# Buffers and earlier loads of their own for the weights of the last expert step, in memory that attention has left

**Profiler page.** One profiled execution on the slowest core, in us unless ns is written; L12 is line 12 of the kernel. 1 busy time (PEld: TensorE's weight loads), 2 busy tenths in 40 slices (PEclk: granted clock), 3 DMA queues, 4 the chain that ended last, 5 costly groups with the idle time before them and its releaser, 6 DMA issues.

```text
span 393.3 us, 9350 instructions
## 1 busy us (share of the span) xinstructions
PE 352.2 (90%) x3068; PEld 225.3 (57%) x3068; DVE 191.6 (49%) x567; ACT 172.9 (44%) x472; POOL 159.5 (41%) x271
## 2 busy tenths in 40 slices
PE   2778788999999999998999999979998999999780
PEld 1556466777777777776776888424443434444330
DVE  2479899967967949767742852112121212111110
ACT  1258979665665565756641311312333232332310
POOL 5354656433522623422221021333656464656411
PEclk9989999999999999999999999989999999999987
DMA  8330102020069300000014999384558696314940
GB/s 239 145 85 3 44 0 72 0 72 2 27 231 408 125 0 27 27 26 3 27 55 168 397 273 363 114 343 147 184 163 287 223 350 209 106 41 159 380 197 20
DMA packets 23326, 56.47 MB, mean 144 GB/s; under 512 B 7275, under 2 KB 14461, under 8 KB 19968
## 3 DMA queue, kind: packets, MB, share of 16 engines
q1 hardware_dynamic: 16704, 48.59, 34.6%
q0 software_dynamic: 2880, 6.31, 5.0%
q10 hardware_dynamic: 3712, 1.22, 1.3%
HBM read 149.94 MB, written 6.82 MB: 399 GB/s over the span
## 4 chain that ended last, share of the span: by engine, by line
PE 30%; issue 27%; POOL 16%; DVE 13%; ACT 5%; DMA 5%; POOLq 1%; DVEq 0%; ACTq 0%
PE ps L651 8%; POOL xs L504 5%; POOL attT L512 5%; PE ps L657 5%; PE ps L578 4%; PE ps L593 3%; DMA rows<-score 3%; POOL pool_carrier L493 3%; POOL out L519 2%; PE ps L632 2%; DVE arena L1127 2%; PE ps L603 2%; ACT arena L935 2%; DVE den L1136 2%; DMA mask_in<-mask 2%
## 5 line engine op out<-in xcount | busy, mean ns | idle before, releaser
L451 POOL TENSOR_TENSOR arena<-arena,rden 128x308 f32<-128x308 f32 x64 | 44.7, 699 | 95.0 <-DVE rden L1140 94.3
L935 ACT ACTIVATE arena<-arena,negtop 128x77 f32<-128x77 f32 x256 | 70.6, 350 | 19.2 <-DVE negtop L1132 19.2
L1356 DVE TENSOR_TENSOR act_g<-act_g,ps 128x512 f32<-128x512 f32 x20 | 13.8, 688 | 90.9 <-PE ps L862 90.9
L493 POOL TENSOR_TENSOR pool_carrier<-neghalf 1x1 f32<-1x1 f32 x60 | 11.0, 183 | 81.2 <-DVE qT L1363 48.3
L603 PE MATMUL ps<-ident,arena 128*77 128x128 f32 x256 | 40.4, 284 | 2.1 <-ACT arena L943 2.1
L862 PE MATMUL ps<-own,qT 128*32 128x512 f32 x320 | 37.9, 615 | 4.4 <-DMA own<-w_experts 3.5
L862 PE MATMUL ps<-arena,qT 128*32 128x512 f32 x320 | 38.1, 617 | 3.8 <-DMA arena<-w_experts 3.6
L651 PE MATMUL ps<-xn2T,w_gu 128*128 (+1 forms) x160 | 39.5, 390 | 0.6 <-ACT xn2T L948 0.6
L603 PEld LDWEIGHTS ps<-ident,arena 128*77 128x77 f32 x256 | 30.0, 150 | 10.6 <-issue 6.7
L651 PEld LDWEIGHTS ps<-xn2T,w_gu 128*128 128x128 f32 x160 | 28.8, 189 | 10.0 <-issue 5.9
L1035 ACT ACTIVATE qT<-ps 128x256 f32<-128x256 f32 x20 | 7.7, 383 | 59.5 <-PE ps L851 59.5
(11 more groups left out here) (149 smaller groups left out, 579.2 us busy)
## 6 DMA issues: line engine op xcount, KB each, us to landing
own<-w_experts SPq DMA_DIRECT2D x44, 1024.0 KB
arena<-w_experts SPq DMA_DIRECT2D x44, 1024.0 KB
own<-w_experts SPq DMA_DIRECT2D x44, 512.0 KB
arena<-w_experts SPq DMA_DIRECT2D x44, 512.0 KB
arena<-x SPq DMA_DIRECT2D x8, 256.0 KB, 3.1
rows<-xn_now SPq DMA_DIRECT2D x7, 256.0 KB, 2.7
base<-x SPq DMA_DIRECT2D x5, 256.0 KB, 2.1
arena<-w_qkvoT SPq DMA_DIRECT2D x4, 256.0 KB, 5.2
```

What stands on the lines that cost most here:

```text
L451: pool.tensor_tensor(prob[k][:, :, :], prob[k][:, :, :], rden[k][:, :].rearrange("p (h o) -> p h o", o=1).to_broadcast([P, HU, K]), ALU.mu ...
L493: pool.tensor_tensor(pool_carrier[:, i:i + 1], neghalf[0:1, 0:1], neghalf[0:1, 0:1], ALU.add).then_inc(parted[i], 1)
L935: ins = act.activation(prob[k][:, h, :], prob[k][:, h, :], ACT.Exp, bias=negtop[k][:, h:h + 1])
```

**Timings so far.**

| step | 8 | 9 | 10 | 11 | 12 | 13 | 14 to 17 | 18 | 19 |
|---|---|---|---|---|---|---|---|---|---|
| lanes with a new expert | 2 | 0 | 1 | 2 | 0 | 1 | 0 | 1 | 3 |

**Computes.**

```python
x = x + attention(layernorm(x), ctx, mask)            # x (8, 256, 256), ctx (8, 77, 256), 16 heads
h = layernorm(x).reshape(2048, 256)
logits = h @ w_router.T                               # (2048, 16)
mask = one_hot(top_k(logits, 1))                      # one expert for each token
scores = sigmoid(logits) * mask
masked_inputs = scores.T[:, :, None] * h[None]
gate, up = split(einsum('eth,ehf->etf', masked_inputs, gate_up_proj), 2)   # 256 -> 2 x 512
expert_out = einsum('etf,efh->eth', up * silu(gate), down_proj)            # 512 -> 256
shared = silu(h @ w_gate.T) * (h @ w_up.T) @ w_down.T
out = x + shared + expert_out.sum(0)
```

**Patch.** Step 19 gets weight buffers of its own. Gate-up parts go to the two halves of `xn2T`, to `w_gu`, and to a new buffer `more_gu` (128 x 2048); down parts go to four quarters of `x1`. SP loads them lane by lane, `load_last(0)` to `load_last(3)`, behind `down_again(13)` to `down_again(16)`, both parts of a lane together. These loads have no condition: four lanes are loaded whole (6.29 MB), where before the three new ones were (4.72 MB). The conditional loads of step 19 (`gate_up_again(19)`, `down_again(19)`) are gone, and the gate-up and down products of step 19 wait for `last_gu_in` and `last_d_in` and read the new buffers.

```diff
--- before.py
+++ after.py
@@ -193,6 +193,9 @@
         w_egu = [own[c][:, 0:gu_w] for c in range(NG)] + [arena[:, c * gu_w:(c + 1) * gu_w] for c in range(NG)]
         w_ed = [own[c][:, gu_w:gu_w + d_w] for c in range(NG)] + [
             arena[:, NG * gu_w + c * d_w:NG * gu_w + (c + 1) * d_w] for c in range(NG)]
+        more_gu = sb("more_gu", [P, gu_w])
+        last_gu = [xn2T[:, 0, :], xn2T[:, 1, :], w_gu[:, :, :].rearrange("p c n -> p (c n)"), more_gu[:, :]]
+        last_d = [x1[:, NTT // 4 * c:NTT // 4 * (c + 1), :].rearrange("p t d -> p (t d)") for c in range(NG)]
         xs = [sb(f"xs{s}", [P, D + 1]) for s in range(2)]
 
         logitT = qT[0][:, :, :].rearrange("p c n -> p (c n)")
@@ -231,6 +234,7 @@
         early_psum, early_tanh, early_gated, early_h, early_down, early_added = (sem(n) for n in (
             "early_psum", "early_tanh", "early_gated", "early_h", "early_down", "early_added"))
         score_ready = sem("score_ready")
+        last_gu_in, last_d_in = sem("last_gu_in"), sem("last_d_in")
         gu_in = [sem(f"gu_in{a}") for a in range(SETS)]
         d_in = [sem(f"d_in{a}") for a in range(SETS)]
         xs_in = [sem(f"xs_in{s}") for s in range(2)]
@@ -358,12 +362,25 @@
                 sp.wait_ge(ed_psum, i - SETS + 1)
                 load_down(i % SETS, experts)
 
+            def load_last(c):
+
+                at, new = end[c]
+                if c == 0:
+                    sp.wait_ge(gu_psum, 4 * R)
+                    sp.wait_ge(base_stored, 16 * B)
+                sp.dma_start(last_gu[c], weights_of(at)[:, 0:gu_w]).then_inc(last_gu_in, 16)
+                sp.dma_start(last_d[c], weights_of(at)[:, gu_w:gu_w + d_w]).then_inc(last_d_in, 16)
+
             now = gate_up_again(SETS)
             for i in range(SETS, NSTEP - 1):
-                then = gate_up_again(i + 1)
+                if i == NSTEP - 7:
+                    end = wanted(SETS - 1, TPS - 1)
+                if i + 1 < NSTEP - 1:
+                    then = gate_up_again(i + 1)
                 down_again(i, now)
+                if 0 <= i - (NSTEP - 7) < NG:
+                    load_last(i - (NSTEP - 7))
                 now = then
-            down_again(NSTEP - 1, now)
 
 
         @block.gpsimd
@@ -853,14 +870,19 @@
 
             def expert_gate_up(i, a, u):
 
-                pe.wait_ge(gu_in[a], 16 * NG * (u + 2))
+                if isinstance(i, int) and i == NSTEP - 1:
+                    homes = last_gu
+                    pe.wait_ge(last_gu_in, 16 * NG)
+                else:
+                    homes = w_egu[a * NG:(a + 1) * NG]
+                    pe.wait_ge(gu_in[a], 16 * NG * (u + 2))
                 pe.wait_ge(xsT_out, i + 1)
                 for part, bank, done in ((0, bank_eg, egate_psum), (1, bank_eu, egu_psum)):
                     for k in range(DC):
                         for c in range(NG):
                             col = k * 2 * FF + part * FF
                             mm = pe.matmul(ps[c * TS:(c + 1) * TS, bank, 0:FF], xsT[:, k, c * TS:(c + 1) * TS],
-                                           w_egu[a * NG + c][:, col:col + FF], start=(k == 0), stop=(k == DC - 1))
+                                           homes[c][:, col:col + FF], start=(k == 0), stop=(k == DC - 1))
                     mm.then_inc(done, 1)
 
             def transpose_hidden(i):
@@ -871,14 +893,19 @@
 
             def expert_down(i, a, u, first2):
 
-                pe.wait_ge(d_in[a], 16 * NG * (u + 2))
+                if isinstance(i, int) and i == NSTEP - 1:
+                    homes = last_d
+                    pe.wait_ge(last_d_in, 16 * NG)
+                else:
+                    homes = w_ed[a * NG:(a + 1) * NG]
+                    pe.wait_ge(d_in[a], 16 * NG * (u + 2))
                 pe.wait_ge(ehT_out, i + 1)
                 if not first2:
                     pe.wait_ge(ys_ready, i - 1)
                 for k in range(FC):
                     for c in range(NG):
                         mm = pe.matmul(ps[c * TS:(c + 1) * TS, bank_d[a], 0:D], hT_e[:, k, c * TS:(c + 1) * TS],
-                                       w_ed[a * NG + c][:, k * D:(k + 1) * D], start=(k == 0), stop=(k == FC - 1))
+                                       homes[c][:, k * D:(k + 1) * D], start=(k == 0), stop=(k == FC - 1))
                 mm.then_inc(ed_psum, 1)
 
             transpose_rows(0, 0)
```

**Estimate beforehand.** PE was taken to bound the expert steps, except step 19, which waits for weights. 2.63 + 1.66 + 0.05 = 4.34 us off the 393.05 us median gives 388.7, stated as 389.0; range 386.0 to 392.5, median 387.0 to 391.0.

**Outcome.** Run time went down by 0.58%.

The changed kernel took 389.89 us in the median of 20 runs (386.81 to 394.3), against 392.49 us for the kernel before in as many (389.6 to 396.9). The ratio is 0.9942, with a 95% interval from 0.9918 to 0.9965: a small gain, 2.3 us (1.4 to 3.2). The gain is within 2%, and the median lies in the range given. The profiled execution of the changed kernel has a span of 385.7 us (device time 387.37), 7.6 less than that of before. Nearly half of this difference isn't the change's, as will be seen.

The account below looks back on a forecast made before the run.

Parts of the forecast that it names:

- The wait of step 19 goes: PE before step 19's gate-up: it starts at 371.32 instead of 373.95, saving 2.63 us.
- Its slow gate-up goes: Step 19, gate-up start to down product: 3.46 us at full clock instead of 5.12, saving 1.66 us.
- The 0.05 us for the transposes: Transposes behind step 19's slow gate-up: 0.60 instead of 0.65 us, saving 0.05 us.
- The clock rival: Step 19: only the stall goes, as the clock may not fall in every execution; gain 2.7 us, time 390.4; chance 0.17.
- the case is near an edge: Argument for that rival: two stalls over 2 us brought a clock fall, those of about 1 us did not.
- What is added on the DMA: 6.29 MB in four portions of 1.57 MB in steps 13 to 16: cost 0, bounds 0 to 1 us.
- The margin of 1.4 us: Step 18's gate-up weights, issued at 356.70, in by 363.7 against 365.12 when wanted.
- The gather rival: Row gathers in four steps, past 6.6 us each, hold up hidden values; chance 0.10, of it 0.04 slower by over 2%.
- the point of 6.6 us: Time a row gather may take before it delays PE's hidden transposes; each us beyond costs one.
- The tail: Kernel's end: base rows, step 17's scatter and step 18's down weights in time; rival chance 0.08, 1 to 4 us lost.
- SP: Eight issues and one more word reading added, eight conditional issues less, on SP: cost 0.
- Skipped loads: Steps 15 to 17: even if empty loads' counts queue behind a whole portion, they finish by 342, wanted at 346.31.

Follow-up runs that it names:

- the two runs with a fill: Kernel before, with 16 unused identity transposes on PE ahead of step 19's gate-up, run twice: 392.88 us (ratio 0.9985) and 393.3 us (0.9993).
- e5_busy2: Changed kernel plus 16 unused identity transposes on PE ahead of step 2's gate-up: 389.07 us, ratio 0.9894 to the kernel before.
- e3_twice: e2_gate_up_only plus one unused 1.05 MB load behind each of the four early gate-up loads: 392.18 us, ratio 0.9931 to the kernel before.
- e4_thrice: e2_gate_up_only plus two unused 1.05 MB loads behind each of the four early gate-up loads: 406.28 us, ratio 1.0291 to the kernel before.
- b1_two_steps: e2_gate_up_only with the new buffers also loaded early with step 2's gate-up weights (4.2 MB): 395.93 us, ratio 1.0031 to the kernel before.
- e2_gate_up_only: Changed kernel with only step 19's gate-up weights loaded early, down weights as before: 387.69 us, ratio 0.9882 to the kernel before.

**Why the prediction was right, and where not.**

**The wait of step 19 goes: right.** It gave 2.63 us and measured 8.83 - 6.30 = 2.53. The 0.1 is the period, which is 6.30 us into step 19 and not 6.20.

**Its slow gate-up goes: right.** 1.66 us foreseen, 5.12 - 3.43 = 1.69 measured. That PE's idling brings the clock down, and that the fall is what costs the 1.7 us, is shown by the two runs with a fill: the load ends the wait at the same point, and the clock doesn't fall. The 0.05 us for the transposes was wrong: they take 0.66 us in the changed kernel as well. In sum 4.34 foreseen and 4.09 and 4.03 measured in the first two pairs: in all four executions with the change's loads (the changed kernel three times, and `e5_busy2`) the stretch from step 18 is 24.01 to 24.09 us, against 28.08 to 28.24.

**The clock rival** (only the stall goes) is half right. At step 19 the clock fell in three of three. At step 2 it fell in seven of the eleven executions without a fill; those with 2.30, 2.42, 2.51, 3.11, 3.72, 3.73 and 4.51 us of waiting fell, those with 2.52, 2.75, 3.25 and 3.51 did not. So among waits of this length it isn't the length that decides, and the prediction's "the case is near an edge" was the wrong reason. The Trainium skill (TensorE: Matmul & The Clock Gate, Part 1) says of a kernel's start that the number of slow matmuls differs from run to run, since the chip's own count runs freely. The seven and four agree with it, at a wait in the middle of a kernel; that this is the reason is argued, no run shows it. A part of executions in which the change gives only 2.5 us is therefore likely, but none was seen.

**What is added on the DMA: cost 0 taken, 0 to 1 us as bounds.** The four executions with the change's loads lost 0, 0, 0.6 and 0.85 us between the steps 13 and 18. The bounds held; 0 as the value was the term that was mis-sized, by some 0.4 us on the mean. The margin of 1.4 us that the prediction worked out for step 18's weights was the right place to look at, and was taken for safe. It had them in 7.0 us after their issue (363.7 - 356.70); in the two executions with a wait PE could use them 9.0 and 8.8 us after it, and 8.4 are there. Of the gathers the prediction said, by the rule of the Trainium skill on order of completion (DMA: Bandwidth & Descriptors, Queues, rings and completion order), that all four would stand near 6.5 us. The trace agrees in direction: they went from 2.8 to 5.9 in the median, with the shortest at 3.3. Whether the order of completion or the shared bandwidth makes them late, no run separates.

**The gather rival**: the point of 6.6 us was slightly low (6.8 and 6.95 by two gaps), the mechanism is there, and its largest price was 0.44 us. It was nowhere the main loss; in `e3_twice` it took 0.35 us, beside 1.25 us that step 18's weights took in the queue.

**The tail**: base rows, the scatter of step 17 and step 18's down weights all came in time, as said. **SP**: no issue was late by it. **Skipped loads**: the prediction allowed for their counts standing in the queue; they don't, as `e4_thrice` shows.

**What stays open.** By the profiles the change is worth 4.1 us less 0.4, about 3.7, or 0.94%. Of the three series of times, each on another chip, the second agrees (0.990 [0.9864, 0.9935]). The third gives 5.7 us, at least 3.8 by its interval (0.9856 [0.9809, 0.9903]). The first, with the most runs, gives 2.3 us, and its interval ends at 3.2. The first and the third exclude each other. One part of the scatter is seen: the word is written between 222.0 and 225.8 us in code that no kernel here has changed, and step 2's clock gives or takes 1.3 to 1.7 us. Whether the first series had fewer falls of the clock at step 19, more waits at step 18, or another draw of the part ahead, isn't settled, for there is one profile of either kernel from it, and both show the full 4.1. The forecast of 389.0 us was 0.9 below the measured median, and that it came so near is in part luck: between the two medians lie 2.6 us where the sum has 4.34, a miss of 1.7, of which 0.6 was made up by the kernel before, whose median of 20 runs is 392.49 and not 393.05, and 0.3 by rounding 388.7 up. The two terms of the sum are right by the profiles; that they show in full in the times of every series is not shown.

**What to carry to other kernels.**

A wait that stands at one step alone is found in the timeline of the engine that bounds the loop, and its price is the wait plus what the clock takes behind it; work in the wait got the second part back in four profiles of four, though no series of times here could tell it from nothing. Before a load is moved into an idle stretch, list everything that shares the DMA there, other engines' small transfers too, with its slack: 1.4 us of slack gave waits in two executions of four. Of a bundle of loads move only what was waited for: gate-up alone did as much here as gate-up and down, with a third less traffic, though the down weights then came with nothing to spare.

**What the runs showed of the hardware.**

- A conditional load that moves nothing isn't held up by the loads ahead of it on the same queue: in `e4_thrice` step 17 began 0.1 us behind its last skipped load, with 2.1 MB issued from 3.8 us before, which take 5.7 us at 369 GB/s, and SP held up by one of those loads until shortly before 364.84.
- Small transfers on another queue suffer when a large amount is put up beside them at the same time: three stores of 0.26 MB on ACT's queue took 14.0 us in the median instead of 2.2, while SP's queue moved 7.15 MB from 240 to 261 us (`b1_two_steps`).
- An indirect gather of 128 rows lands in 2.8 us where the DMA moves 74 GB/s, in 4.3 at 247, in 5.9 at 321 and in 6.7 at 369 (medians of the gathers issued from 330 to 366 us; mean rates of 333 to 358 us, in the kernel before, `e2_gate_up_only`, the changed kernel and `e3_twice`): it grows before the mean rate is near the highest.
- Behind waits of 2.3 to 4.5 us at the same step, the granted clock fell in seven executions of eleven, with no order by the length of the wait. Behind 2.06 us at another step (`e4_thrice`, step 17) it fell, behind waits for weights of up to 1.44 us at the expert steps it never did. With PE at work through a part of the wait, idling at most 1.44 us in one piece, it fell in none of four.
